# A lag of one more row tile for the turning and multiplying of the layer-normed tile in the neighbour-sum stage of a two-layer graph kernel

### Which function is being tuned?

```python
keep = Ab & (cumsum(Ab, axis=1) <= 64)                 # Ab = adj > 0
xj = leaky_relu((keep @ X / max(cnt, 1)) @ W_nb.T + b_nb)
xi = leaky_relu(X @ W_line.T + b_line)
h  = layernorm(X + xi + where(cnt > 0, xj, 0))         # layer 0
Wh = h @ W + bW
e  = Wh @ a1 + b1 + (Wh @ a2 + b2).T
e  = where(adj > 0, where(e > 0, e, 0.2 * e), -9e15)
out = layernorm(h + softmax(e) @ Wh)                   # layer 1
```

### What was edited?

The turning of the layer-normed tile (`transpose_h`), its copy out of PSUM (`copy_hT`), its product with the attention weights (`make_v`) and the two evictions of the product (`high_v`, `low_v`) take tile t-2 in step t instead of tile t-1. On TensorE the turning moves from behind the third quarter of the sums to behind the first, and the product from behind the fourth to ahead of it. On ScalarE the copy moves from behind the second half of the flags to ahead of the first, right behind the first cut of tile t-1. The last step now does tiles T-2 and T-1 one after the other, the first of them ahead of `sum_v`.

```diff
--- before.py
+++ after.py
@@ -823,6 +823,16 @@
 
             @block.scalar
             def _(act):
+                def copy_hT(t):
+                    act.wait_ge(h_transposed, t + 1)
+                    if not early(t, 1):
+                        act.wait_ge(v_done, t)
+                    nc.scalar.activation(hT[:].rearrange("p h d -> p (h d)"), bank[4][:, :].bitcast(F16), ACT.Copy).then_inc(hT_ready, 1)
+
+                def high_v(t):
+                    act.wait_ge(v_done, t + 1)
+                    nc.scalar.activation(halves(v_high, t), hw_v, ACT.Copy, scale=V_SCALE).then_inc(vh_ready, 1)
+
                 def step(t, u, prev=True, mask=True, nxt=True, main=True):
                     v = 1 - u
                     if prev:
@@ -846,6 +856,8 @@
                         if not early(t, 2):
                             act.wait_ge(h_transposed, t - 1)
                         nc.scalar.activation(h_cut[:, 0, :], xx[v][:, :], ACT.Copy, scale=H_SCALE).then_inc(hh_ready, 1)
+                    if not early(t, 2):
+                        copy_hT(t - 2)
                     if mask:
                         mask_flags(act, t + 2, u, 0)
                     if is_step(t, T - 1):
@@ -856,20 +868,25 @@
                                                  bias=b_shift).then_inc(bpos_ready, 1)
                     if mask:
                         mask_flags(act, t + 2, u, 1)
-                    if prev:
-                        act.wait_ge(h_transposed, t)
-                        if not early(t, 2):
-                            act.wait_ge(v_done, t - 1)
-                        nc.scalar.activation(hT[:].rearrange("p h d -> p (h d)"), bank[4][:, :].bitcast(F16), ACT.Copy).then_inc(hT_ready, 1)
-                    if prev:
-                        act.wait_ge(v_done, t)
-                        nc.scalar.activation(halves(v_high, t - 1), hw_v, ACT.Copy,
-                                             scale=V_SCALE).then_inc(vh_ready, 1)
+                    if not early(t, 2):
+                        high_v(t - 2)
+                    if is_step(t, T):
+                        copy_hT(T - 1)
+                        high_v(T - 1)
 
                 run_steps(act, step)
 
             @block.vector
             def _(dve):
+                def low_v(t):
+                    dve.wait_ge(vh_ready, t + 1)
+                    nc.vector.scalar_tensor_tensor(out=halves(v_low, t), in0=hw_v,
+                                                   scalar=V_SCALE, in1=halves(v_high, t),
+                                                   op0=ALU.mult, op1=ALU.subtract).then_inc(vl_ready, 1)
+                    nc.vector.scalar_tensor_tensor(out=ab[:, :, bass.ds(t, 1)], in0=hw_ab.unsqueeze(2),
+                                                   scalar=sc[:, I_AB:I_AB + 1], in1=cab[:, 0:2].unsqueeze(2),
+                                                   op0=ALU.mult, op1=ALU.add).then_inc(ab_ready, 1)
+
                 def step(t, u, prev=True, mask=True, nxt=True, main=True):
                     v = 1 - u
                     if prev:
@@ -907,14 +924,10 @@
                             nc.vector.tensor_tensor_reduce(out=junk_first[:, 0:KNOWN * P], in0=m_first[:, k, 0:KNOWN * P],
                                                            in1=b_pos[:, 0:KNOWN * P], scale=1.0, scalar=0.0, op0=ALU.mult,
                                                            op1=ALU.max, accum_out=rowm[:, k:k + 1]).then_inc(rowmax_ready, 1)
-                    if prev:
-                        dve.wait_ge(vh_ready, t)
-                        nc.vector.scalar_tensor_tensor(out=halves(v_low, t - 1), in0=hw_v,
-                                                       scalar=V_SCALE, in1=halves(v_high, t - 1),
-                                                       op0=ALU.mult, op1=ALU.subtract).then_inc(vl_ready, 1)
-                        nc.vector.scalar_tensor_tensor(out=ab[:, :, bass.ds(t - 1, 1)], in0=hw_ab.unsqueeze(2),
-                                                       scalar=sc[:, I_AB:I_AB + 1], in1=cab[:, 0:2].unsqueeze(2),
-                                                       op0=ALU.mult, op1=ALU.add).then_inc(ab_ready, 1)
+                    if not early(t, 2):
+                        low_v(t - 2)
+                    if is_step(t, T):
+                        low_v(T - 1)
 
                 run_steps(dve, step)
 
@@ -944,41 +957,48 @@
                         if t % 4 == 3:
                             last.then_inc(b_spread, 1)
 
+                def transpose_h(t):
+                    pe.wait_ge(hl_ready, t + 1)
+                    if not early(t, 1):
+                        pe.wait_ge(hT_ready, t)
+                    dst = bank[4][:, :].bitcast(F16)
+                    for h in range(2):
+                        for k in range(KB):
+                            last = nc.tensor.transpose(dst[:, h * D + k * P:h * D + (k + 1) * P], h_cut[:, h, k * P:(k + 1) * P], ident16[:, :])
+                    last.then_inc(h_transposed, 1)
+
+                def make_v(t):
+                    pe.wait_ge(hT_ready, t + 1)
+                    if not early(t, 1):
+                        pe.wait_ge(vl_ready, t)
+                        pe.wait_ge(ab_ready, t)
+                    for acc, cols in hw_at:
+                        for k in range(KB):
+                            for hx, hw in PASSES:
+                                last = nc.tensor.matmul(acc, hT[:, hx, k * P:(k + 1) * P], watt[:, hw, k, cols],
+                                                        start=(k == 0 and (hx, hw) == PASSES[0]), stop=(k == KB - 1 and (hx, hw) == PASSES[-1]))
+                    last.then_inc(v_done, 1)
+
                 def step(t, u, prev=True, mask=True, nxt=True, main=True):
-                    v = 1 - u
                     if main:
                         sums(t, u, 0)
+                        if not early(t, 2):
+                            transpose_h(t - 2)
                         if is_step(t, T - 1):
                             spread_b()
                         sums(t, u, 1)
+                        sums(t, u, 2)
+                        if not early(t, 2):
+                            make_v(t - 2)
+                        sums(t, u, 3)
                     if is_step(t, T):
+                        transpose_h(T - 2)
+                        make_v(T - 2)
                         pe.wait_ge(ones_ready, 1)
                         pe.wait_ge(vl_ready, VSUM_HALF)
                         sum_v(0, VSUM_HALF)
-                    if main:
-                        sums(t, u, 2)
-                    if prev:
-                        pe.wait_ge(hl_ready, t)
-                        if not early(t, 2):
-                            pe.wait_ge(hT_ready, t - 1)
-                        dst = bank[4][:, :].bitcast(F16)
-                        for h in range(2):
-                            for k in range(KB):
-                                last = nc.tensor.transpose(dst[:, h * D + k * P:h * D + (k + 1) * P], h_cut[:, h, k * P:(k + 1) * P], ident16[:, :])
-                        last.then_inc(h_transposed, 1)
-                    if main:
-                        sums(t, u, 3)
-                    if prev:
-                        pe.wait_ge(hT_ready, t)
-                        if not early(t, 2):
-                            pe.wait_ge(vl_ready, t - 1)
-                            pe.wait_ge(ab_ready, t - 1)
-                        for acc, cols in hw_at:
-                            for k in range(KB):
-                                for hx, hw in PASSES:
-                                    last = nc.tensor.matmul(acc, hT[:, hx, k * P:(k + 1) * P], watt[:, hw, k, cols],
-                                                            start=(k == 0 and (hx, hw) == PASSES[0]), stop=(k == KB - 1 and (hx, hw) == PASSES[-1]))
-                        last.then_inc(v_done, 1)
+                        transpose_h(T - 1)
+                        make_v(T - 1)
 
                 run_steps(pe, step)
```

### Where does the old version spend its time?

One profiled execution on the slowest core, in us unless ns is written; L12 is line 12 of the kernel. 1 busy time (PEld: TensorE's weight loads), 2 busy tenths in 40 slices (PEclk: granted clock), 3 DMA queues, 4 the chain that ended last, 5 costly groups with the idle time before them and its releaser, 6 DMA issues. The chain is left out here.

```text
span 1640.4 us, 28305 instructions
## 1 busy us (share of the span) xinstructions
PE 1474.7 (90%) x10528; PEld 887.7 (54%) x10528; DVE 1205.7 (74%) x1879; ACT 965.5 (59%) x1777; POOL 187.9 (11%) x156
## 2 busy tenths in 40 slices
PE   3989978888888888888888599999999999999996
PEld 2444434444444444444445267777767676767764
DVE  5777875556665566566645597989898989989882
ACT  5744533445444454454533466786877778686973
POOL 1101101222222222222220000000000000000000
PEclk9999989999999999999999799999999999999998
DMA  5531247767786677678851412132231313131101
GB/s 211 199 103 45 96 130 191 197 187 228 216 222 190 187 225 220 184 222 223 214 140 71 103 53 66 40 96 59 55 99 42 99 51 103 51 102 33 57 27 52
DMA packets 248086, 208.64 MB, mean 127 GB/s; under 512 B 208224, under 2 KB 208224, under 8 KB 239840
## 3 DMA queue, kind: packets, MB, share of 16 engines
q1 hardware_dynamic: 239984, 181.71, 39.6%
q0 software_dynamic: 8048, 26.22, 4.1%
HBM read 115.61 MB, written 41.94 MB: 96 GB/s over the span
## 5 line engine op out<-in xcount | busy, mean ns | idle before, releaser
L930 PE MATMUL psum<-reg_ab,reg_c 128*128 128x512 f16 x2048 | 465.9, 387 | 7.8 <-PEq L384 7.8
L1330 PE MATMUL psum<-reg_ab 128*128 128x385 f16 x1024 | 335.7, 328 | 18.4 <-ACT reg_ab L1077 13.0
L930 PEld LDWEIGHTS psum<-reg_ab,reg_c 128*128 128x128 f16 x2048 | 203.0, 100 | 245.7 <-issue 26.0
L1332 PE MATMUL psum<-reg_ab 128*128 128x385 f16 x1024 | 335.2, 327 | 0.0
L1331 PE MATMUL psum<-reg_ab 128*128 128x384 f16 x1024 | 335.1, 327 | 0.0
L1070 ACT ACTIVATE reg_ab<-reg_ab,reg_c 128x512 f32<-128x512 f32 x256 | 170.2, 712 | 132.5 <-DVE reg_ab L1198 132.3
L303 ACT ACTIVATE reg_c<-reg_c 128x512 uint8<-128x512 f16 x256 | 157.5, 618 | 142.8 <-DVE reg_c L292 142.8
L1344 PE MATMUL psum<-reg_ab 128*128 128x128 f16 x1024 | 178.5, 219 | 0.0
L1343 PE MATMUL psum<-reg_ab 128*128 128x128 f16 x1024 | 178.5, 218 | 0.0
L1345 PE MATMUL psum<-reg_ab 128*128 128x128 f16 x1024 | 178.3, 218 | 0.0
L725 PE MATMUL psum<-reg_ab 128*128 128x512 f16 x768 | 173.4, 383 | 0.3 <-ACT reg_ab L510 0.3
(11 more groups left out here) (164 smaller groups left out, 1803.9 us busy)
## 6 DMA issues: line engine op xcount, KB each, us to landing
reg_c<-in_adj SPq DMA_DIRECT2D x64, 1024.0 KB, 6.0
m_scratch<-reg_c SPq DMA_DIRECT2D x64, 256.0 KB, 6.6
reg_c<-m_scratch SPq DMA_DIRECT2D x32, 512.0 KB, 3.8
r_scratch<-reg_ab POOLq DMA_DIRECT2D x32, 256.0 KB, 2.3
r_in<-r_scratch SPq DMA_DIRECT2D x32, 256.0 KB, 2.6
hb_scratch<-xx POOLq DMA_DIRECT2D x32, 256.0 KB, 6.7
reg_c<-hb_scratch SPq DMA_DIRECT2D x8, 1024.0 KB, 5.7
reg_ab<-in_x SPq DMA_DIRECT2D x7, 1024.0 KB, 7.3
```

The source lines that it names most:

```text
L930: last = nc.tensor.matmul(bank[u][:, :], keepT[u][:, turned_at(j) * P:(turned_at(j) + 1) * P], y_parts[:, j, part, :], start=(j == 0 and p ...
L1330: nc.tensor.matmul(bank[k][:, 0:D + 1 - P], h, v_rows[:, j, P:D + 1], start=(g == 0 and jj == 0), stop=False, skip_group_check=True)
L1332: last = nc.tensor.matmul(bank[k][:, 0:D + 1 - P], l, v_rows[:, j, P:D + 1], start=False, stop=end, skip_group_check=True)
```

### How fast was the old version?

| what | value |
|---|---|
| time, median of 3 runs | 1641.36 us (1638.72 to 1644.39) |
| profiled execution | 1642.07 us, span 1640.4 us |
| granted TensorE clock, mean of the span | 0.972 |
| busy, share of the span | TensorE 90%, VectorE 74%, ScalarE 59%, GpSimd 11% |
| DMA, mean over the span | 127 GB/s |
| DMA, 395 to 960 us | 184 GB/s |
| L749 (`sum_v`), 370 to 1000 us | 64 matmuls, 14.4 us busy |

### What happened to the run time?

New time over old: 1.0056, so slower.

| kernel | median us | runs | range us | ratio to the kernel before, 95% interval |
|---|---|---|---|---|
| before | 1644.64 | 42 | 1626.88 to 1667.59 | 1 |
| changed | 1650.83 | 42 | 1645.32 to 1656.84 | 1.0056 (1.0042 to 1.0069) |

The changed kernel is slower by 0.56%. The ratio leaves out runs in the chip's slow state, so it is not the quotient of the two medians (1.0038). The runs of the changed kernel lie much closer together than those of the kernel before.

A forecast was written before the change was run, and what follows sets the result against it. The prediction took an untouched second loop through the gather, as long as the changed path, to limit the gain: 17 us off the steps, about 10.3 us added in the last step, net about 6 us off, 1635 us, range 1614 to 1651.

The forecast's parts named there:

- The steps get shorter: Steps where the gather's reader L333 does not already wait: 13 of 23 get shorter by perhaps 1 us each.
- the loop of flags, store, gather and kept masks: Second loop through GpSimd's gather, mask_keep and places back to flags: same length, untouched; gather 3.0 us in the median.
- TensorE's 56 us of waiting: TensorE's waits for copied hT (32.0 us) and second cut (29.5 us, less 5.5 us): removable, not all on the path.
- The other side: In the steps: VectorE runs ahead, the earlier 1 MB load collides with the gather; 1650 us, slower had chance 0.26.
- the tail: The time the last step gives back at the barrier, about 10.3 us added.
- the rival: In the steps: earlier adjacency load lengthens the gather loop by the little won; 1650 us, slower had chance 0.26.
- The last step: At the end, copy, product of tile T-2 and sum_v come before the last turning: about 10.3 us added.
- The mask-free steps at the end: Two steps without masks at the end of the stage: 2 us off each.

### Why was the prediction wrong?

The forecast was 1635 us, about 6 us off. The measured outcome, 0.56% slower (1650.83 against 1644.64 us), has two causes, and each was taken away by itself. The larger one: the lag lets VectorE run ahead, a 1 MB adjacency load goes out just ahead of the small gather on which the next masks depend, the gather lands in 4.1 us instead of 3.0 us (medians), and the loop that sets the step grows with it. With that load held until the gather had landed, and nothing else changed, the gather took 2.6 us and the kernel 1618.66 us, 2.0% faster than the kernel before (1650.99 us on that chip). The smaller one: the last step is about 10 us longer. With only that step reordered the kernel took 1645.03 us against the same 1650.99 us, 0.3% faster.

1. *The steps get shorter* (13 us off: 13 of 23 steps, by about 1 us each). This is the step that failed. The kernel's usual steps went from 19.60 to 20.66 us. The argument had seen the loop of flags, store, gather and kept masks and had called it untouched, and it took the 13 steps in which the gather's reader did not wait as free to get shorter. But that loop held these steps too. From the reader to the next gather it took 16.6 us in every kernel, with the lag and without it (means of 16.55 to 16.66 us in the kernel before, the changed one, and both of them with the load held), so the steps differ by the time from the gather's issue to its reader: 3.00 us in the usual steps before, 4.11 us after, 2.64 us after with the load held. Even without the collision the step of 19.28 us is only 0.3 us below the usual one before, not 1 us. The 3.0 us was read as a constant, while it held only as long as the load stood behind the gather. In the kernel before, VectorE's places operation (L292), which releases the load, ended about when the gather landed; with the lag it ended 0.8 us ahead of the gather's issue.

2. *TensorE's 56 us of waiting* (for the copied tile ahead of its product and for the second cut ahead of its turning). They did go from the steps, as forecast, and 58.7 us of waiting for the turned mask came in their place (part of the stage, 400 to 970 us), since the mask comes out of the longer loop. An idle time of the busiest engine is only won if nothing else ends the step at the same moment.

3. *The other side* (VectorE runs ahead, the load collides with the gather, the little that was won is lost and the tail remains, 1650 us). The mechanism is what happened; it stood as the rival, and slower had a chance of 0.26. That the time agrees to 1 us is in part luck: in the two profiled executions the steps lost 9.6 us rather than nothing, the last step lost 9.7 us, the stretch where masks run out won 6.5 us, and 5.1 us were won ahead of tile 9, of which the rival said nothing. The rows of the prediction show the gather and not the load, and where the load would go once VectorE no longer waited was not worked out.

4. *What the kernel before lost.* The prediction did not see that some of its steps were long: three of 21 took 23.9 us. In them the gather was issued just behind the start of the places operation, and its instruction took 2.6 to 3.1 us instead of 0.99 us. These three held 14.7 of the 18.6 us for which the gather's reader waited in the kernel before. In the trace of the changed kernel the gather always comes after the places operation and no step is long. A changing number of long steps would also explain why runs of the kernel before spread over 41 us and those of the changed one over 12 us; the steps of the single runs were not seen. That the long steps went paid for part of the collision: the mean step grew by 0.45 us only, not by 1.06 us.

5. *The last step* (1.0 us for the copy, 2.8 us for the product, 7.2 us for sum_v, less 0.7 us: 10.3 us added at the barrier). The sum came out: the trace shows 9.7 us more from the last second cut to the attention stage. In its terms there was luck: the product took 5.3 us and not 2.8 us, and the last product, which the sum took as unchanged, made that good, as it ran in 2.8 us instead of 5.3 us; sum_v took 7.3 us. *The mask-free steps at the end* (4 us off) gave 6.5 us.

6. *What the lag is worth without the collision.* With the load held in both kernels, the lag took the time from 1636.37 to 1618.66 us with the longer last step, and to 1608.91 us with that step reordered. The steps went from 19.95 to 19.28 us; over 23 steps that is 15 us. That this is close to the 13 us of the forecast is luck. From the gather's reader to the next gather nothing got shorter (16.66 us without the lag, 16.64 us with it). What got shorter is the time from the gather's issue to its reader, 3.30 us without the lag and 2.64 us with it, for which the forecast had no term: with the lag the gather is issued when the places operation has ended, while without it the two ran side by side, and in five of 21 steps the gather's instruction was held up.

### What carries over to other kernels?

Before a wait is taken away, part the loop that sets the step into its legs, and see whether the wait lies in one of them. Then follow the engine that is set free: list the transfers that its next operations release, and see whether one of them now stands ahead of a small transfer on which the critical loop waits; a latency read from a trace holds only for the order in which it was read. Let a bulk load that is not urgent wait for the small urgent transfer; one semaphore wait was worth 2.6% of the changed kernel here (ratios to the kernel before of 0.9796 and 1.0056). When a pipeline gets one stage deeper, write down what the drain now does one after the other, and put independent work into its waits.

### What did the runs show of the hardware?

A GpSimd gather that was issued while a VectorE operation with two inputs in SBUF (L292) ran was held up: 2.87 us for the instruction instead of 0.99 us, ending 0.9 us behind the VectorE operation (500.96 + 2.29 = 503.25 us and 501.25 + 2.87 = 504.12 us), while a gather issued 0.3 us ahead of that operation took its 0.99 us (711.02 and 711.32 us). The VectorE operation was not held up in turn: it took 2.29 us in both cases. The Trainium skill, page "SBUF — State Buffer", section "Who interferes with whom", says that a VectorE instruction with two SBUF inputs contends with a GpSimd instruction that reads SBUF, and that the order of issue decides which of them blocks. The traces agree for the gather that came second; that a gather which came first blocks VectorE they do not show. That the port is the cause was not tried by an experiment.

The gather landed in 4.1 us with the 1 MB load issued just ahead of it, in 3.0 us in the kernel before, and in 2.6 us with the load held (medians). The Trainium skill, page "DMA: Bandwidth & Descriptors", section "Queues, rings and completion order", says that each DMA engine goes round its queues packet by packet. A sharing of the engines between the two queues agrees with these three numbers; the packets themselves were not looked at.

TensorE's granted clock fell behind waits. Windows of the changed kernel: a wait for the turned mask and the 16 matmuls behind it, then the long wait of the last step and the product behind it (window, length, busy us and instructions of PE, PEld, DVE, ACT and POOL, granted clock, DMA share, GB/s).

```profile
716.50:719.80 3.30, 0.00 (x0) 0.00 (x0) 2.95 (x3) 0.31 (x1) 2.39 (x1) 0.86 0.96 215
719.90:726.10 6.20, 6.20 (x16) 2.27 (x17) 3.38 (x16) 3.33 (x11) 1.28 (x2) 0.53 1.03 273
...
884.90:894.30 9.40, 0.00 (x0) 0.00 (x0) 6.33 (x11) 3.64 (x7) 0.06 (x1) 0.75 0.00 0
894.40:899.60 5.20, 5.20 (x25) 3.63 (x26) 0.00 (x0) 0.00 (x0) 1.66 (x2) 0.50 0.14 54
```

Behind 3.3 us without work the 16 matmuls ran at 0.53, nearly all at the lower level of 1.2 GHz, and took 6.47 us instead of 3.62 us; behind 9.4 us the product ran at 0.50 and took 5.32 us instead of 2.81 us. So the slow quarter behind the wait of 3.3 us cost about 2.9 us, and the slow product behind the wait of 9.4 us about 2.5 us, the latter on the path to the barrier. The former did not set the step: ScalarE, which reads the sums, waited for them only twice between 400 and 970 us, 5.7 us in all.
